# Adjacency quarters through GpSimd's queue, converted to bfloat16, in a ring of 16, with the stages in a new order

### What is the reference?

```python
h = jnp.maximum(_layernorm(x, axis=-1), 0.0)            # x: 8192 x 128, float32
# _L0_gnn_ref(h, W, a, adj, 8192):                       # adj: 8192 x 8192, int32, 0 or 1, sparse
h = input @ W
e = leaky_relu((h[:M] @ a_src)[:, None] + (h @ a_dst)[None, :], negative_slope=0.2)
valid = (adj[:M] > 0) & (h.sum(axis=1) != 0)[None, :]
att = softmax(where(valid, e, NEG), axis=1)
att = where(valid, att, 0.0)
L = valid.sum(axis=1)
attention = where(att >= 1e-4, att, 0.0) * L[:, None]
attention = where((att.max(axis=1) > 1e-4)[:, None], attention, 0.0)
h_prime = attention @ h
x = x + elu(h[:M] + h_prime)
```

### What was edited?

The 32 quarters of the adjacency are issued from GpSimd's queue and not from SyncE's, six of them ahead of GpSimd's constants, and the transfer converts int32 to bfloat16. The ring for them is the same memory, cut into 16 places of half the size. The last quarter of each tile from 1 on has its mask made on VectorE. VectorE takes over two small operations ("var", "less_mean") from GpSimd. The core's own rows of x come in another layout, one piece for each partition, and are loaded behind the fourth quarter. All four engines have new orders; gathers now stand in GpSimd's order among the loads: gather 0 behind load 29, gather 1 behind load 31.

```diff
@@ -40,8 +40,10 @@
 HEAVY_COLS = N // min(spread for _, spread in SPREADS)
 QUARTERS = 4
 QC = N // QUARTERS
-MASKERS = {t: "A" if t == 0 else "AAAA" for t in range(NTILE)}
+MASKERS = {t: "A" if t == 0 else "AAAV" for t in range(NTILE)}
 RING = 8
+
+ADJ_RING = 2 * RING
 BANK = 512
 SPLIT = 256
 RUN = 4
@@ the orders
-VECTOR_ORDER = """own 0, keys 0, keys 1, decode 0, keys 2, keys 3, bounds 0, decode 1, keys 4, bounds 1, keys 5, rank
-                  0, rank 1, pick 0, keys 6, pick 1, keys 7, decode 2, pick 2, stats 0, keys 8, pick 3, keys 9, decode
-                  3, pick 4, keys 10, bounds 2, keys 11, stats 1, rank 2, z 0, stats 2, pick 5, stats 3, pick 6, stats
-                  4, bounds 3, keys 12, keys 13, rank 3, decode 4, pick 7, rank 4, bounds 4, keys 14, z 1, pick 8,
-                  keys 15, stats 5, max 0, decode 5, keep 0, z 2, keys 16, keys 17, z 3, stats 6, stats 7, z 4, max 1,
...
+VECTOR_ORDER = """keys 0, keys 1, decode 0, mask 1.3, bounds 0, own 0, keys 2, keys 3, decode 1, mask 2.3, rank 0,
+                  bounds 1, rank 1, keys 4, mask 3.3, keys 5, pick 0, decode 2, pick 1, keys 6, mask 4.3, keys 7,
+                  stats 0, pick 2, pick 3, stats 1, bounds 2, rank 2, pick 4, keys 8, keys 9, mask 5.3, decode 3, pick
+                  5, keys 10, stats 2, keys 11, stats 3, pick 6, mask 6.3, bounds 3, rank 3, z 0, stats 4, keys 12,
+                  pick 7, stats 5, rank 4, stats 6, z 1, pick 8, max 0, mask 7.3, keys 13, decode 4, keys 14, z 2,
+                  bounds 4, rank 5, keep 0, keys 15, stats 7, z 3, pick 9, mask 8.3, decode 5, z 4, max 1, keys 16,
+                  rank 6, keep 1, z 5, keys 17, stats 8, decode 6, z 6, bounds 5, rank 7, max 2, elu 0, pick 10, keep
+                  2, z 7, stats 9, max 3, pick 11, elu 1, bounds 6, rank 8, keep 3, stats 10, pick 12, z 8, max 4, elu
...
+SCALAR_ORDER = """mask 0.0, mask 1.0, mask 1.1, mask 1.2, mask 2.0, mask 2.1, mask 2.2, mask 3.0, own_norm 0, mask
+                  3.1, own_T 0, mask 3.2, own_y 0, own_T 1, mask 4.0, own_y 1, mask 4.1, mask 4.2, own_T 2, mask 5.0,
+                  norm 0, mask 5.1, own_y 2, mask 5.2, turned 0, mask 6.0, mask 6.1, norm 1, mask 6.2, norm 2, norm 3,
+                  mask 7.0, turned 1, mask 7.1, norm 4, mask 7.2, turned 2, exp 0, norm 5, mask 8.0, turned 3, mask
+                  8.1, turned 4, norm 6, mask 8.2, att 0, norm 7, turned 5, att 1, exp 1, turned 6, sums 0, turned 7,
...
+TENSOR_ORDER = """pack 0.0, pack 1.0, pack 1.1, pack 1.2, bounds 0, pack 1.3, pack 2.0, pack 2.1, pack 2.2, bounds 1,
+                  own_turn 0, pack 2.3, lists 0, own 0, own_turn 1, own 1, pack 3.0, pack 3.1, pack 3.2, lists 1, pack
+                  3.3, own_turn 2, lists 2, pack 4.0, pack 4.1, lists 3, own 2, bounds 2, pack 4.2, lists 4, pack 4.3,
+                  lists 5, turn 0, pack 5.0, pack 5.1, pack 5.2, pack 5.3, z 0, lists 6, pack 6.0, pack 6.1, bounds 3,
+                  pack 6.2, pack 6.3, lists 7, turn 1, pack 7.0, z 1, lists 8, pack 7.1, turn 2, pack 7.2, z 2, turn
+                  3, pack 7.3, turn 4, bounds 4, pack 8.0, z 3, lists 9, att 0, pack 8.1, z 4, pack 8.2, turn 5, att
+                  1, pack 8.3, bounds 5, z 5, turn 6, sums 0, turn 7, product 0, att 2, z 6, att 3, att 4, turn 8, z
+                  7, lists 10, sums 1, lists 11, att 5, product 1, z 8, bounds 6, att 6, turn 9, sums 2, lists 12, att
+                  7, product 2, z 9, turn 10, sums 3, product 3, att 8, z 10, sums 4, turn 11, product 4, att 9, z 11,
+                  turn 12, sums 5, att 10, product 5, z 12, sums 6, att 11, product 6, sums 7, att 12, product 7, sums
...
-POOL_ORDER = """own 0, gather 0, gather 1, gather 2, root 0, gather 3, gather 4, root 1, root 2, gather 5, gather 6,
-                root 3, root 4, gather 7, gather 8, root 5, root 6, root 7, finish 0, gather 9, root 8, gather 10,
-                finish 1, gather 11, root 9, gather 12, finish 2, root 10, root 11, finish 3, root 12, finish 4,
-                finish 5, finish 6, finish 7, finish 8"""
-SYNC_ORDER = """load 1, load 2, load 3, load 4, load 5, load 6, load 7, load 8, store 0, store 1, store 2, store 3,
+POOL_ORDER = """load 7, load 8, load 9, load 10, load 11, load 12, load 13, load 14, load 15, load 16, load 17, load
+                18, load 19, load 20, own 0, load 21, load 22, load 23, load 24, load 25, load 26, load 27, load 28,
+                load 29, gather 0, load 30, load 31, gather 1, load 32, root 0, gather 2, gather 3, gather 4, root
+                1, gather 5, root 2, root 3, gather 6, root 4, gather 7, root 5, gather 8, root 6, root 7, gather 9,
+                root 8, finish 0, gather 10, root 9, gather 11, finish 1, root 10, gather 12, root 11, finish 2,
+                finish 3, root 12, finish 4, finish 5, finish 6, finish 7, finish 8"""
+FIRST_LOADS = "load 1, load 2, load 3, load 4, load 5, load 6"
+SYNC_ORDER = """own 0, store 0, store 1, store 2, store 3,
@@ -138,7 +143,7 @@
 
 def build(nc):
     x = nc.dram_tensor("x", (N, D), FP32, kind="ExternalInput").ap()
-    x_rows = nc.dram_tensor("x_rows", (NTILE, P, D), FP32, kind="ExternalInput").ap()
+    x_rows = nc.dram_tensor("x_rows", (P, NTILE, D), FP32, kind="ExternalInput").ap()
     adj = nc.dram_tensor("adj", (LIGHT, QUARTERS, P, QC), I32, kind="ExternalInput").ap()
     adj_heavy = nc.dram_tensor("adj_heavy", (P, HEAVY_COLS), I32, kind="ExternalInput").ap()
     adj_heavy_rows = nc.dram_tensor("adj_heavy_rows", (QUARTERS, P, QC), I32, kind="ExternalInput").ap()
@@ -188,7 +193,8 @@
         wa = sb("wa", [P, 2])
         w_z = sb("w_z", [P, P])
 
-        adj_ring = sb("adj_ring", [P, RING, QC], I32)
+        adj_whole = sb("adj_whole", [P, RING, QC], I32)
+        adj_ring = adj_whole[:, :, :].bitcast(BF16).rearrange("p r (h c) -> p (r h) c", h=2)
         mask_ring = sb("mask_ring", [P, RING, QC], BF16)
 
 
@@ -436,9 +445,16 @@
             kind = MASKERS[t][c]
             eng.wait_ge(MASK_SEM[kind], sum(MASKERS[quarter_at(i)[0]][quarter_at(i)[1]] == kind for i in range(q + 1)))
 
+        def adj_at(q):
+
+            return adj_ring[:, (q - 1) % ADJ_RING, :] if q else adj_whole[:, RING - 1, :]
+
         def wait_adj(eng, q):
 
-            eng.wait_ge(adj_in[q % RING], 16 * (q // RING + 1))
+            if q:
+                eng.wait_ge(adj_in[(q - 1) % ADJ_RING], 16 * ((q - 1) // ADJ_RING + 1))
+            else:
+                eng.wait_ge(heavy_in, 16)
             if q >= RING:
                 eng.wait_ge(packed_ready, q - RING + 1)
 
@@ -470,18 +486,15 @@
 
         @block_ctx.sync
         def _(sp):
-            sp.dma_start(adj_ring[:, 0, :], adj_heavy).then_inc(adj_in[0], 16)
+            sp.dma_start(adj_whole[:, RING - 1, :], adj_heavy).then_inc(heavy_in, 16)
             sp.dma_start(w_sb, w).then_inc(w_in, 16)
             sp.dma_start(a_sb[:, 0:1], a[D:2 * D, :]).then_inc(w_in, 16)
             sp.dma_start(a_sb[:, 2:3], a[0:D, :]).then_inc(w_in, 16)
-            sp.dma_start(x_own[:, :, :], x_rows.rearrange("t p d -> p t d")).then_inc(x_own_in, 16)
-
-            def load(t):
-                for c in range(QUARTERS):
-                    q = quarter_no(t, c)
-                    if q >= RING:
-                        wait_mask(sp, q - RING)
-                    sp.dma_start(adj_ring[:, q % RING, :], adj[t - 1, c]).then_inc(adj_in[q % RING], 16)
+
+            def own_in(_):
+
+                sp.wait_ge(adj_in[QUARTERS - 1], 16)
+                sp.dma_start(x_own[:, :, :], x_rows).then_inc(x_own_in, 16)
 
             def store(t):
                 sp.wait_ge(out_ready, t + 1)
@@ sync
                 sp.wait_ge(max_ready, NTILE)
                 sp.dma_start(h_sums[:, :], zs[SPARE:P, :]).then_inc(h_sums_in, 16)
 
-            in_order(SYNC_ORDER, {"load": load, "store": store, "sums": sums})
+            in_order(SYNC_ORDER, {"own": own_in, "store": store, "sums": sums})
 
             sp.wait_ge(flags_ready, 1)
             count = sp.value_load(f_count[0:1, 0:1], min_val=0, max_val=P)
@@ -520,14 +533,23 @@
         @block_ctx.gpsimd
         def _(pool):
             o = Order(pool, pchain)
+            def load(q):
+                t, c = quarter_at(q)
+                if q > ADJ_RING:
+                    wait_mask(pool, q - ADJ_RING)
+                if (q - 1) % ADJ_RING // 2 == RING - 1:
+                    wait_mask(pool, 0)
+                pool.dma_start(adj_ring[:, (q - 1) % ADJ_RING, :], adj[t - 1, c]).then_inc(adj_in[(q - 1) % ADJ_RING], 16)
+
             last_node = pool.alloc_register("last_node")
             pool.reg_mov(last_node, N - 1)
+            in_order(FIRST_LOADS, {"load": load})
             pool.memset(ident[:, :], 0.0).then_inc(filled, 1)
             pool.memset(neg_half[:, :], -0.5).then_inc(consts, 1)
             pool.memset(a_sb[:, 1:2], 1.0).then_inc(consts, 1)
             pool.memset(f_far[:, :], -VALID_ABOVE).then_inc(consts, 1)
```

(75 more changed lines are left out.)

### What did one profiled run look like?

How to read it: one execution, slowest core, us unless ns; L and a number is a source line. 1 busy time by engine, 2 the same in 40 slices (tenths; PEclk the granted TensorE clock), 3 DMA queues, 4 the chain that set the end, 5 groups by cost and what they waited for, 6 DMA issues and landing times.

```text
span 212.4 us, 2250 instructions; the slowest of 8 cores (200.6 to 212.4 us)
## 1 busy us (share of the span) xinstructions
PE 118.7 (56%) x488; PEld 59.1 (28%) x489; DVE 123.1 (58%) x603; ACT 112.3 (53%) x158; POOL 79.1 (37%) x157
## 2 busy tenths in 40 slices
PE   0070854759663066640986337975775748685720
PEld 0020112232310041120232122453352536453610
DVE  0049819839672028332259677396988895579360
ACT  5303779777653055583796579546115334665210
POOL 8805100000637005313147768043456488410200
PEclk9999975785965555555589655796588855799555
DMA  5699999999999899998999742000010121000000
GB/s 164 188 329 327 338 353 335 335 350 333 344 311 98 204 300 350 355 316 244 344 344 327 178 153 67 0 2 0 14 28 25 30 45 34 8 17 19 16 18 17
DMA packets 8796, 38.55 MB, mean 182 GB/s; under 512 B 1626, under 2 KB 3930, under 8 KB 4554
## 3 DMA queue, kind: packets, MB, share of 16 engines
q1 hardware_dynamic: 7530, 35.81, 50.1%
q0 software_dynamic: 1248, 2.56, 8.5%
HBM read 37.82 MB, written 0.52 MB: 180 GB/s over the span
## 4 chain that ended last, share of the span: by engine, by line
DMA 50%; PE 11%; DVE 10%; ACT 9%; POOL 8%; issue 6%; SPq 4%; DVEq 0%; ACTq 0%; POOLq 0%
DMA adj_ring<-adj 50%; ACT mask_ring L643 4%; ACT work L669 3%; PE bank L1142 3%; POOL work L607 3%; POOL root L619 3%; PE bank L1239 2%; SPq L484 2%; PE bank L1220 2%; DVE work L944 1%; POOL less_mean L617 1%; DVE work L922 1%; ACT work L682 1%; POOL less_mean L621 1%; ACT xT L678 1%
## 5 line engine op out<-in xcount | busy, mean ns | idle before, releaser
L643 ACT ACTIVATE mask_ring<-adj_ring,neg_half 128x2048 bf16<-128x2048 int32 x33 | 65.8, 1999 | 52.0 <-DMA adj_ring<-adj 49.0
L1142 PE MATMUL bank<-mask_ring,pack_w 128*128 128x512 bf16 x132 | 52.0, 535 | 26.1 <-ACT mask_ring L643 26.0
L607 POOL DMA_INDIRECT work<-x,idx x39 | 40.2, 1032 | 66.7 <-DVE idx L905 57.8
L793 DVE MAX8 V<-bank 128x8 f32<-128x64 f32 (+2 forms) x72 | 15.6, 282 | 24.5 <-PE bank L1142 12.2
L1142 PEld LDWEIGHTS bank<-mask_ring,pack_w 128*128 128x128 bf16 x132 | 12.6, 117 | 54.9 <-ACT mask_ring L643 34.1
L669 ACT ACTIVATE work<-work,less_mean,root 128x128 f32<-128x128 f32 x39 | 16.3, 481 | 12.1 <-POOL less_mean L621 12.1
L1220 PE MATMUL bank<-xT,w_z 128*128 128x384 f32 (+2 forms) x26 | 16.1, 711 | 9.2 <-ACT xT L678 8.6
L1239 PE MATMUL bank<-work 128*128 128x127 f32 (+2 forms) x78 | 13.8, 333 | 6.7 <-ACT work L692 4.0
L1140 PE MATMUL bank<-cell_no,cell_w 3*128 3x512 bf16 x18 | 10.0, 554 | 10.8 <-ACT mask_ring L643 10.4
L1209 PE MATMUL bank<-ident,work 128*128 128x128 f32 x39 | 8.6, 342 | 12.8 <-ACT xT L678 7.1
L1239 PEld LDWEIGHTS bank<-work 128*128 128x128 f32 x78 | 12.3, 240 | 8.8 <-ACT work L692 6.6
(11 more groups left out here) (153 smaller groups left out, 197.9 us busy)
## 6 DMA issues: line engine op xcount, KB each, us to landing
adj_ring<-adj SPq DMA_DIRECT2D x32, 1024.0 KB, 25.3
adj_ring<-adj_heavy SPq DMA_DIRECT2D x1, 1024.0 KB, 5.9
work<-x,idx POOLq DMA_INDIRECT x39, 6.3
x_own<-x_rows SPq DMA_DIRECT2D x1, 576.0 KB, 12.3
out<-x_own SPq DMA_DIRECT2D x7, 63.5 KB
w_y<-w SPq DMA_DIRECT2D x1, 64.0 KB, 5.6
out<-x_own SPq DMA_DIRECT2D x1, 59.0 KB
a_sb<-a SPq DMA_DIRECT2D x2, 0.5 KB, 7.2
```

Of the source, the lines that this page charges most:

```text
L607: pool.indirect_dma_start(out=G[:, e, :], out_offset=None, in_=x[:, :], in_offset=bass.IndirectOffsetOnAxis(ap=idx[:, e:e + 1], axis=0), b ...
L643: nc.scalar.activation(mask_ring[:, q % RING, :], adj_ring[:, q % RING, :], ACT.Sign, bias=neg_half[:, 0:1]).then_inc(act_mask, 1)
L793: last = nc.vector.max(keys_of(n)[:, i, 0, k0:k0 + 8], segs[:, m, :, :])
L1142: last = nc.tensor.matmul(bank, pack_w[:, c * (QC // CELLS) + k, :], of_bank(mask_ring[:, q % RING, k * CELLS:(k + 1) * CELLS], bk), start ...
```

### What were the times without the change?

| | before |
|---|---|
| time, median of 3 runs | 210.81 us (209.89 to 213.01) |
| time of the profiled execution | 214.14 us |
| its span, slowest core | 212.4 us (cores 200.6 to 212.4 us) |
| PE busy, share of the span | 118.7 us, 56% |
| DVE busy | 123.1 us, 58% |
| ACT busy | 112.3 us, 53% |
| POOL busy | 79.1 us, 37% |
| DMA, mean over the span | 182 GB/s, 38.55 MB |

### What was predicted before the run?

Adjacency transfers were taken to bound the first 128 us. Gather 0 landing at 98 us plus 106 us of remaining VectorE work gave a 204 us span, some 2 us more as kernel time: 206 us, range 191 to 223 us.

### Faster or slower?

Run time went up by 6.3%.

The change makes the kernel slower: 225.66 us (median of 4 runs, 224.2 to 226.57) against 211.63 us (209.89 to 213.01) for the kernel before in the same runs, a ratio of 1.063 with a 95% interval of 1.050 to 1.076. Medians here are of all runs, but ratios with an interval leave out runs in which the cores of one die were slowed. The profiled execution took 224.2 us and its longest core 222.5 us.

What follows compares the result with a forecast made beforehand.

Steps and rivals of the forecast that it cites:

- gather 0 would land behind the 29th quarter: GpSimd's queue: gather 0, issued behind load 29, lands only at about 98 us; before, first gathers took a median 6.3 us.
- the stream would run at 335 GB/s for want of gathers beside it: Adjacency transfers: with no gather beside them, the 34.6 MB end near 107 us instead of 128.
- VectorE would start again at 98 us with about 90 us of work left, at 85% busy, and the span end at 204 us: VectorE after gather 0 lands: about 90 us of work at 85% busy takes 106 us; 98 + 106 = 204 us.
- the forecast's sum: Landing time in GpSimd's queue, reading at 335 GB/s from 4 us: 4 + 31.5/0.335 = about 98 us for gather 0.
- The small gain that was forecast: Whole kernel: 206 us, the faster stream paying for late gathers; faster by over 2% given 0.44, within 2% 0.22.
- The slower side: Converting transfers stay at 305 GB/s or below, gather 0 lands at 107 us, kernel 215 us or more; slower given 0.34.
- the masks and the deeper ring would matter little: Deeper ring buys little where DMA engines were busy anyway; VectorE takes 8 of 33 masks of 2.0 us from ScalarE.
- mostly waits: ScalarE, from which 8 of 33 masks are taken, was called an engine that mostly waits.

### Why was the prediction wrong?

**The cause of the measured outcome.** The gathers stand in GpSimd's queue behind the quarters of the adjacency that were issued ahead of them. Gather 0, issued at 57.06 us, gave its rows to VectorE at 103.50 us, and VectorE idled for 38.24 us and then for another 7.44 us on gather 1. With the quarters put back on SyncE's queue as int32 in a ring of 8, all masks on ScalarE, and the new stage orders kept, the same gather was used 9.9 us after its issue. That kernel took 201.83 us; the full change took 225.66 us. With queue, conversion, ring and masks left as changed, and only the rows of the first five chunks fetched by SyncE's queue (other rows of x, of the same size), the kernel took 206.36 us. So the place in the queue accounts for some 19 of the 24 us.

**That gather 0 would land behind the 29th quarter: right.** With only 8 quarters issued ahead the delay from issue to use fell from 46.4 to 23.7 us, and the kernel took 210.97 us. The Trainium skill, "DMA: Bandwidth & Descriptors", Queues, rings and completion order, states that on each DMA engine descriptors are consumed in ring order and that the engine takes turns between the queue rows that have work; the traces agree, with 46.4 us in the quarters' queue and 16.6 us (56.1 to 72.7) for rows from SyncE's queue beside the same stream.

**That the stream would run at 335 GB/s for want of gathers beside it: right in size.** From 33 to 106 us the kernel after read about 344 GB/s, where the kernel before averaged 276 GB/s from 66 to 97 us. That the missing gathers are the reason is not isolated by a run. But the faster stream could not pay for the wait: ScalarE had made the seventeenth quarter's mask by 67 us, its next stage needed gather 0, and every later quarter only lay in the ring until VectorE went on.

**That VectorE would start again at 98 us with about 90 us of work left, at 85% busy, and the span end at 204 us: this is the step that failed, in its start.** Two terms were missing from it. The first is a slower start of the stream, 5.5 us. The forecast let it run at its full rate from 4 us on, but from 6 to 17 us the core wrote only 126 and 140 GB/s (172 is the full rate of the converting stream), and the 0.6 MB of own rows, now behind the fourth quarter, were in it too. The fifteenth quarter, due at 54 us by the forecast's sum, came at 58.9 us, and gather 0 could be used at 103.5 us. The second term is a second wait, 11.2 us: gather 1 was issued at 63.3 us, behind two more quarters, and held VectorE until 114.7 us. Two quarters at 3.05 us are 6.1 us of that. In the rest the core wrote only 81 GB/s for a time (106 to 111 us), for a reason that no run shows. In these 11.2 us VectorE did 2.97 us of work.

From 114.7 us on, 89.6 us of work took 107.8 us, 83% busy, against 106 us in the forecast. That this term came out so near is in part luck: VectorE's whole work was 131.5 us and not some 128, and 3 us of it fell between the two gathers. So 98 should have read 114.7, which is 16.7 of the 18.5 us between the forecast span of 204 us and the 222.5 us measured.

**The direction.** The small gain that was forecast, 206 us against 210.8, was a margin of 2% between a faster stream and late gathers, with a term of 11 us left out of it. The slower side, at 215 us or more, was named for another reason, a stream that stays at 305 GB/s; the stream was fast, and the kernel slower than that all the same. Comparing with the kernel before alone hid the size of the cost too. The new stage orders, with the late own rows and the two small operations on VectorE, brought 12 us by themselves (201.83 against 213.86 us for the kernel before beside it, part of it perhaps through a higher granted clock), and the new way of the quarters then took some 24 us. In the old stage orders it took 6 us (220.19 against 213.86 us).

**That the masks and the deeper ring would matter little: not isolated.** VectorE's masks took 0.68 us each, and the hole is there without them too (a wait of 42.55 us in the old orders, with all masks on ScalarE). The ring of 16 did matter, for the worse: it let 16 quarters go ahead of a gather, and with 8 ahead the kernel took 210.97 and not 225.66 us. That ScalarE "mostly waits" was also read too low: it was busy 53% of the span before, and 32.9 of the first 54 us.

### What carries over to other kernels?

Before moving bulk transfers into a queue that also carries small, latency-bound ones, multiply the number of bulk transfers issued ahead by the time of one. Here that is 15 quarters at 3.05 us, or 46 us, and gather 0 waited 46.4 us: each small transfer waits about that long, and a deeper ring makes it longer. Then go on to the second and third of the small ones in the same way, since each holds up the order behind it, and find when the work really resumes. Price a stage order and a queue apart, each without the other; here a gain of 12 us and a loss of some 24 us were in one change.

### What did the runs show of the hardware that was not expected?

- Converting int32 to bfloat16 in the transfer cost no rate: about 344 GB/s read for 172 GB/s written, against 335 GB/s for plain transfers before. It brought no clear gain either.
- Small transfers at the start came later with six quarters issued at once from GpSimd's queue: the two columns of `a` took 13.5 us to land and not 7.2, and TensorE's first matmul started at 17.26 us and not at 11.10. With the quarters on SyncE's queue behind them they took 6.8 us, and in the three other kernels that issue six quarters first from GpSimd's queue 11.4 to 14.1 us.
- ScalarE's mask took 1.99 us from bfloat16 and 2.00 us from int32, so half the bytes gave it nothing; VectorE's took 0.68 us from bfloat16.
- The rate fell at times when gathers were in flight, with the DMA engines as busy as ever: 98 GB/s from 64 to 69 us before, at 9 tenths, and 81 GB/s written from 106 to 111 us after. That the gathers cause it is only an inference from the time at which it happens; no run isolated it.
